# Eight-core perceiver block: query matrix first in the load queue, key product with its contraction outermost, first weight pieces held behind the last context half

## The chip, the cores and the metric

One Trainium2 chip. The same program runs on 8 of its cores, each on 8 of the 64 sequences of the batch. The metric is the device time of the slowest core, in microseconds (us).

## What is computed

The reference is one block of three residual parts, all in float32:

```python
x = x + xattn(layernorm(x), ctx)     # Q = LN(x) Wq + bq, K = ctx Wk + bk, softmax(Q K^T / sqrt(512)) @ ctx
x = x + attn(layernorm(x))           # 32 query heads, 8 key heads, 4-bit weights with group scales, rotary, causal
x = x + ffn(layernorm(x))            # gate, up, down with block-scaled fp6 inputs and fp4 weights
```

x is (64, 32, 512) and the context (64, 257, 512). The change is in the first part (called the head here) and in what is loaded and prepared beside it.

## The kernel before

Each core holds 8 sequences of 32 tokens, 256 tokens, as two tiles T = 0, 1 of 128 tokens (4 sequences each). Five engines run five hand-ordered instruction streams, tied by semaphores; within a stream everything runs in the order written, and a wait holds back all that stands behind it.

**Cross-attention.** The product Q Wk^T is formed once for the tokens, so that keys need no projection of their own. TensorE turns the normalised x (line 406), multiplies it with Wq (line 418, 32 matmuls; ScalarE evicts with the bias at line 1039), multiplies the result with Wk (line 426, 32 matmuls; ScalarE evicts at line 1044 into QP), and forms 16 narrow products with the key bias (line 431). `scores_x(T)` (line 440) takes QP against the transposed context THT. VectorE and ScalarE do the softmax (`softmax_x`, `exp_x`, `finish_x`). `turn_p` (lines 448, 449) turns the probabilities, `attend_last` (line 456) and `attend` (line 462) multiply them with the context. `attend(T)` runs over two halves h of 128 keys; the semaphore `ctx_in[T][h]` reaches 32 when both transfers of a half are in.

**From attention to the projections.** On VectorE `residual_x(T)` adds the result to x (line 781) and forms the layernorm statistics (lines 659 to 663). GpSimd takes the inverse root (`root(2+T)`, line 1187). VectorE normalises (`ln_apply(2+T, T)`, line 668). TensorE turns it (`turn_x1`, line 406), with filler matmuls (`stay_busy`, line 472) behind each turn. ScalarE writes the high half (line 1058), VectorE the low half (`x1_low`, line 787). The first projection matmul (line 499) needs both tiles' halves and the first weight piece.

**Weight pieces.** GpSimd issues the 4-bit weights as 20 pieces (`load_piece`, line 1191). VectorE takes the zero point off each (`zero_point(i)`, line 754). Pieces 0 and 1 are issued when `ctx_in[1][0]` is full. Pieces 2 and 3 are issued when feed-forward chunks 4 and 5 have landed. Ahead of them stand, in GpSimd's order, root(0) and root(1); root(2) and root(3) stand behind pieces 0 and 1.

**Feed-forward weights.** 12 chunks are loaded by SyncE (`load_ff`, line 349). ScalarE takes their sizes (`ff_sizes(c)`, line 1025), and VectorE quantises pairs of them in slices placed between other work (`ff_scales`, `ff_floor`, `ff_rounded`, `ff_capped` at line 726, `ff_last` at line 731). Chunks 4 and 5 are issued only when piece 0 has landed (`piece_in[0]`).

**The load queue.** SyncE issues, in this order: x, the constants, the scales, chunks 0 and 1, Wq, the biases, Wk, chunks 2 and 3, the transposed context of 8 sequences (line 361), the last context row, and the context in 8 transfers (line 359) ordered (T, h) = (0,0), (0,1), (1,0), (1,1), two for each.

**The projections.** From line 499 on, TensorE multiplies 24 units over 4 groups each, in skewed steps, and ScalarE scales each unit's bank between groups (line 1072). `ff_sizes(4)` stands in ScalarE's stream in step 1, `ff_sizes(5)` in step 2.

Of the kernel before, what the change touches and what calls it, by code (L numbers as in the profile page):

```python
# [27 lines left out]
P = 128  # L28
S = 32
D = 512  # L30
KC = D // P
# [59 lines left out]
def build(nc, x, ctx, ctx_t, wq_t, bq, wk, bk, pieces, s_qkv, s_o, ff, consts, out):  # L91
# [3 lines left out]
    QB = P // S  # L95
# [5 lines left out]
    with es:  # L101
# [55 lines left out]
        bqS, bkS = sm.take([KC]), sm.take([KC])  # L157
# [186 lines left out]
        @block.sync  # L344
        def _(sp):
            def load_ff(c):
                if c >= FF_SLOTS:
                    sp.wait_ge(ff_step, FF_STEPS * ((c - FF_SLOTS) // 2) + 12 + c % 2)
                sp.dma_start(FA[:, c % FF_SLOTS], ff[:, FF_CHUNK * c:FF_CHUNK * (c + 1)]).then_inc(ff_in[c % FF_SLOTS], 16)  # L349

            def turn_ff(c):
                dst = (WG[:, c // KC, c % KC].rearrange("p (f o) -> p f o", o=P) if c < 2 * KC else
                                                      WD[:, :, (c - 2 * KC) * P:(c - 2 * KC + 1) * P])
                sp.wait_ge(ff_step, FF_STEPS * (c // 2 + 1))
                sp.dma_start_transpose(dst, FM[:, c // 2, c % 2 * FF_CHUNK:(c % 2 + 1) * FF_CHUNK]).then_inc(ff_turned, 16)

            def load_ctx(T, h, half):
                b = QB * T + 2 * half
                sp.dma_start(CN[:, b:b + 2, h], ctx[b:b + 2, h * P:(h + 1) * P, :].rearrange("b p d -> p b d")).then_inc(ctx_in[T][h], 16)  # L359
            def load_keys(b):  # L360
                sp.dma_start(THT[:, b], ctx_t[b]).then_inc(keys_in[b // QB], 16)  # L361
            sp.dma_start(X[:], x.rearrange("(t p) d -> p t d", p=P)).then_inc(x_in, 16)
            sp.dma_start(CT[:], consts).then_inc(consts_in, 16)
            sp.dma_start(SQ[:], s_qkv).then_inc(scales_in, 16)
            sp.dma_start(SO[:], s_o).then_inc(scales_in, 16)
            load_ff(0)
            load_ff(1)
            sp.dma_start(WqT, wq_t.rearrange("(k p) d -> p k d", p=P)).then_inc(wq_in, 16)
            sp.dma_start(bqS, bq).then_inc(bias_in, 16)
            sp.dma_start(bkS, bk).then_inc(bias_in, 16)  # L370
            sp.dma_start(Wk, wk.rearrange("(k p) d -> p k d", p=P)).then_inc(wk_in, 16)
            load_ff(2)
            load_ff(3)
            for b in range(QB):
                load_keys(b)
            for b in range(QB, B):
                load_keys(b)
            sp.dma_start(CL[0:B], ctx[:, KH * P, :]).then_inc(last_in, 16)
            for T in range(NT):
                for h in range(KH):  # L380
                    load_ctx(T, h, 0)
                    load_ctx(T, h, 1)
            sp.wait_ge(piece_in[0], 16)
            load_ff(4)
            load_ff(5)
            sp.wait_ge(piece_in[2], 16)
            load_ff(6)
            load_ff(7)
            sp.wait_ge(piece_in[5], 16)
            for c in range(8, NFF):  # L390
                load_ff(c)
            sp.wait_ge(s_done, NT * PAIRS)
            for c in range(NFF):
                turn_ff(c)
            for T in range(NT):
                sp.wait_ge(y_ready, T + 1)
                sp.dma_start(out[T * P:(T + 1) * P, :], OUT[:, T]).then_inc(y_out[T], 16)
            for T in range(NT):
                sp.wait_ge(y_out[T], 16)

        @block.tensor
        def _(pe):
# [17 lines left out]
                mm.then_inc(qt_done, 1)  # L420
            pe.wait_ge(wk_in, 16)
            pe.wait_ge(bias_in, 32)
            pe.wait_ge(qt_ready, KC)
            for m in range(KC):
                for k in range(KC):
                    mm = pe.matmul(ps[:, 2 + m // 2, m % 2 * TOK:(m % 2 + 1) * TOK], Wk[:, k, m * P:(m + 1) * P], QT[:, k],
                                   start=(k == 0), stop=(k == KC - 1))
                mm.then_inc(qp_done, 1)
            for T in range(NT):
                for k in range(KC):  # L430
                    mm = pe.matmul(ps[:, QB_BANK, 400 + T:401 + T], QT[:, k, T * P:(T + 1) * P], bkS[:, k:k + 1],
# [2 lines left out]

            def scores_x(T):
                pe.wait_ge(keys_in[T], 16 * QB)
                pe.wait_ge(qp_ready, KC)
                for k in range(KC):
                    for j in range(QB):
                        mm = pe.matmul(ps[S * j:S * (j + 1), SX_BANK[T], 0:KEYS], QP[:, k, T * P + S * j:T * P + S * (j + 1)],  # L440
                                       THT[:, QB * T + j, k], start=(k == 0), stop=(k == KC - 1))
                mm.then_inc(sx_done, 1)
# [26 lines left out]
            def stay_busy(bank, n):  # L469

                for _ in range(n):
                    pe.matmul(ps[:, bank], FM[:, 0, 0:P], FM[:, 0, P:P + 512], start=True, stop=True)  # L472
# [7 lines left out]
            attend(1)  # L480
            pe.wait_ge(ff_step, FF_STEPS)
            turn_x1(0)
            stay_busy(2, 10)
            turn_x1(1)
            stay_busy(2, 6)

# [168 lines left out]
        def _(v):  # L655
# [9 lines left out]
            def ln_apply(n, T, done):  # L665
                k = n % 2
                v.wait_ge(ln_root, n + 1)
                v.tensor_scalar(XN[:, T], X[:, T], mv[:, k, 0:1], rstd[:, k], ALU.subtract, ALU.mult).then_inc(done, 1)  # L668
# [156 lines left out]
            ff_rounded(1)  # L825
            residual_x(0)
            ln_apply(2, 0, x1n_ready)
            residual_x(1)
            x1_low(0)
            ln_apply(3, 1, x1n_ready)  # L830
            zero_point(0)
            x1_low(1)
            ff_capped(1)
            zero_point(1)
            ff_last(1)


            def heads(ap):
# [181 lines left out]
        def _(act):  # L1020
# [9 lines left out]
                act.activation(xnT[:, :, T * P:(T + 1) * P], ps[:, 4 + T].rearrange("p (k c) -> p k c", k=KC),  # L1030
                               ACT.Copy).then_inc(xt_ready, 1)
            ff_sizes(0)
            ff_sizes(1)
            act.wait_ge(bias_in, 32)
            for m in range(KC):
                if m == 2:
                    ff_sizes(2)
                act.wait_ge(qt_done, m // 2 * 2 + 2)
                act.activation(QT[:, m], ps[:, m // 2, m % 2 * TOK:(m % 2 + 1) * TOK], ACT.Identity,
                               bias=bqS[:, m:m + 1]).then_inc(qt_ready, 1)  # L1040
            ff_sizes(3)
            for m in range(KC):
                act.wait_ge(qp_done, m // 2 * 2 + 2)
                act.activation(QP[:, m], ps[:, 2 + m // 2, m % 2 * TOK:(m % 2 + 1) * TOK], ACT.Copy).then_inc(qp_ready, 1)

            def exp_x(T):
# [136 lines left out]
        @block.gpsimd  # L1183
        def _(po):
            def root(n):
                po.wait_ge(ln_step, 3 * n + 3)
                po.tensor_tensor(rstd[:, n % 2], vare[:, n % 2], mhalf, ALU.pow).then_inc(ln_root, 1)

            def load_piece(i):

                po.dma_start(piece(i), pieces[i]).then_inc(piece_in[i % SLOTS], 16)  # L1191

            po.wait_ge(consts_in, 16)
            root(0)
            root(1)
            po.wait_ge(ctx_in[1][0], 32)
            load_piece(0)
            load_piece(1)
            root(2)
            root(3)  # L1200
            po.wait_ge(ff_in[0], 32)
            load_piece(2)
            po.wait_ge(ff_in[1], 32)
            load_piece(3)

            def load_after(i, u, g):

                po.wait_ge(h_done[u % BANKS], KC * (u // BANKS) + g + 1)
                load_piece(i)
            for u, i in LOAD_UNIT.items():  # L1210
                assert i < SLOTS or u >= 2 * (i - SLOTS) + KC + 1
                load_after(i, u, 0)
            load_after(17, UNITS - 1, 0)
            load_after(18, UNITS - 1, 1)
            load_after(19, UNITS - 1, KC - 1)
            root(4)
            po.wait_ge(x2_squares, 1)
            po.tensor_scalar(vare[:, 1], squares, 1.0 / D, LN_EPS, ALU.mult, ALU.add).then_inc(x2_var, 1)
            po.wait_ge(x2_var, 1)
            po.tensor_tensor(rstd[:, 1], vare[:, 1], mhalf, ALU.pow).then_inc(ln_root, 1)  # L1220

            def inter_scaled(T, ch):
                at, src, y8, _, _ = inter_part(T, ch)
                po.wait_ge(i_step, 3 * (3 * T + ch + 1))
                to_float8(po, y8, src, part_of(inv, T, ch)).then_inc(i_scaled, 1)

            def inter_back(T, ch):
                _, _, _, y8c, z = inter_part(T, ch)
                po.wait_ge(i_clip, 3 * T + ch + 1)
                scale_back(po, z, y8c, part_of(ebits, T, ch)).then_inc(i_ready, 1)  # L1230
            for n in range(3 * NT - 1):
                inter_scaled(*divmod(n, 3))
                if n >= 1:
                    inter_back(*divmod(n - 1, 3))
            inter_back(*divmod(3 * NT - 2, 3))
# [73 lines left out]
```

## Time and profile before

| what | us |
|---|---|
| times of three runs, sorted | 236.92, 239.04, 239.58 |
| median | 239.04 |
| span of the slowest core (5) in the profiled execution | 236.9 |
| spans of the eight cores | 228.0 to 236.9 |
| TensorE busy, VectorE busy, ScalarE busy on core 5 | 192.3, 190.5, 157.3 |

The profiled execution's own time is not marked among the three. Its span of 236.9 equals the lowest, 236.92, to a tenth, so next to nothing lies around the span. A time is set by whichever core ends last in that execution.

### The profile page before, as it was taken

Reading aid. Unit: us, or ns where it says so; the run is one execution under the profiler, and the core shown is the slowest. Engines: PE = TensorE matmul, PEld = TensorE weight load, DVE = VectorE, ACT = ScalarE, POOL = GpSimd, SP = SyncE. Lnnn points to the kernel's source line nnn. Section 1 sums busy time; section 2 is a strip of 40 time slices with the busy share of each in tenths; the row PEclk is TensorE's granted clock in tenths of the full one; section 3 lists DMA queues with packets and bytes.
Section 4 is the critical chain, followed back from the end, with each engine's and each line's share of the span. In section 5 each row is a group of like instructions: output and inputs, shape, how many; then the busy total and the mean of one; then the engine's idle time right before and its main releaser. Section 6 shows DMA issues by size and latency. Waiting matters only on the chain.

```text
span 236.9 us, 4321 instructions; the slowest of 8 cores (228.0 to 236.9 us)
## 1 busy us (share of the span) xinstructions
PE 192.3 (81%) x1667; PEld 122.0 (52%) x1667; DVE 190.5 (80%) x315; ACT 157.3 (66%) x375; POOL 26.3 (11%) x41
## 2 busy tenths in 40 slices
PE   0329899899668678987997978789989899999954
PEld 0218686315334455644675655467846577644421
DVE  0899981657649999999999987896699595698992
ACT  2231511302799998999879999884999499854321
POOL 0200000030110000000000112000000000021770
PEclk9999886877888888888688888686888589999999
DMA  5989999997599988199525876990999309000002
GB/s 147 268 298 297 345 326 328 332 192 158 165 166 216 194 176 235 27 201 214 89 35 89 145 104 121 138 176 6 167 203 174 69 0 125 0 1 3 0 0 89
DMA packets 27587, 35.62 MB, mean 150 GB/s; under 512 B 18472, under 2 KB 18856, under 8 KB 27568
## 3 DMA queue, kind: packets, MB, share of 16 engines
q1 hardware_dynamic: 24688, 24.87, 39.7%
q0 software_dynamic: 2880, 10.49, 27.3%
q8 instruction: 13, 0.21, 0.3%
q14 instruction: 6, 0.05, 0.1%
HBM read 40.99 MB, written 0.52 MB: 175 GB/s over the span
## 4 chain that ended last, share of the span: by engine, by line
PE 30%; ACT 28%; SPq 15%; DVE 14%; DMA 6%; issue 4%; POOL 1%; POOLq 1%; ACTq 0%; DVEq 0%
ACT ps L1072 16%; PE ps L576 8%; SPq L359 7%; PE ps L499 6%; DMA region<-ctx 6%; PE ps L472 5%; PE ps L527 4%; ACT region L1087 4%; ACT FT L1025 4%; SPq L361 3%; SPq L349 2%; PE ps L541 2%; ACT ps L1132 2%; DVE region L900 2%; DVE region L957 1%
## 5 line engine op out<-in xcount | busy, mean ns | idle before, releaser
L499 PE MATMUL ps<-lnT,WR 128*128 128x256 f16 x384 | 62.0, 308 | 16.2 <-ACT ps L1072 14.5
L1072 ACT ACTIVATE ps<-ps,RQ 128x256 f32<-128x256 f32 x144 | 59.8, 615 | 6.5 <-PE ps L499 6.5
L499 PEld LDWEIGHTS ps<-lnT,WR 128*128 128x128 f16 x384 | 35.5, 106 | 41.2 <-ACT ps L1072 31.6
L1132 ACT ACTIVATE ps<-ps,RO 128x256 f32<-128x256 f32 x98 | 37.3, 511 | 5.4 <-PE ps L576 5.1
L576 PE MATMUL ps<-region,WR 128*128 128x256 f16 x256 | 37.6, 306 | 2.8 <-DVE ps L927 1.5
L576 PEld LDWEIGHTS ps<-region,WR 128*128 128x128 f16 x256 | 25.8, 107 | 13.2 <-issue 5.4
L1191 POOL DMA_DIRECT2D WR<-pieces x20 | 11.5, 577 | 124.9 <-PE ps L499 78.9
L1087 ACT ACTIVATE region<-ps,SQ 128x256 f32<-128x256 f32 x48 | 24.4, 654 | 1.1 <-PE ps L499 1.1
L859 DVE TENSOR_TENSOR region<-region,CT 128x512 f32<-128x512 f32 x32 | 20.5, 682 | 1.5 <-ACT region L1087 1.4
L717 DVE TENSOR_TENSOR FI<-FA,FI 128x1408 f16<-128x1408 f32 x12 | 19.1, 1616 | 0.0
L1025 ACT ACTIVATE FT<-FA 128x1408 bf16<-128x1408 bf16 x12 | 18.0, 1500 | 0.5 <-DMA FA<-ff 0.5
L900 DVE TENSOR_TENSOR region<-ps,region 128x512 f16<-128x512 f32 x16 | 10.2, 681 | 5.5 <-ACT region L1103 5.4
L418 PE MATMUL ps<-region,WR 128*128 128x256 f32 x32 | 9.4, 466 | 5.8 <-DMA WR<-wq_t 5.8
L754 DVE TENSOR_SCALAR WR<-WR 128x2048 f16<-128x2048 bf16 x20 | 13.7, 684 | 0.0
L541 PE MATMUL ps<-region 32*128 32x128 f32 x128 | 11.6, 331 | 1.2 <-DVE region L900 1.2
L527 PE MATMUL ps<-region 64*32 64x128 f32 x512 | 11.9, 335 | 0.0
L541 PEld LDWEIGHTS ps<-region 32*128 32x128 f32 x128 | 9.8, 230 | 3.6 <-issue 3.6
L472 PE MATMUL ps<-FM 128*128 128x512 bf16 x45 | 11.5, 409 | 0.0
L418 PEld LDWEIGHTS ps<-region,WR 128*128 128x128 f32 x32 | 7.6, 241 | 7.6 <-DMA WR<-wq_t 6.2
L406 PE MATMUL ps<-CT,XN 128*128 128x128 f32 x16 | 3.8, 400 | 8.7 <-DVE XN L668 8.7
L1103 ACT ACTIVATE region<-ps 128x512 f16<-128x512 f32 x16 | 9.1, 652 | 2.4 <-PE ps L541 2.4
L608 PE MATMUL ps<-region 128*128 128x512 bf16 (+1 forms) x48 | 10.1, 357 | 0.7 <-DVE region L979 0.5
(118 smaller groups left out, 267.3 us busy)
## 6 DMA issues: line engine op xcount, KB each, us to landing
WR<-pieces POOLq DMA_DIRECT2D x20, 512.0 KB, 6.9
FA<-ff SPq DMA_DIRECT2D x12, 704.0 KB, 9.1
region<-ctx_t SPq DMA_DIRECT2D x8, 514.0 KB, 17.1
region<-ctx SPq DMA_DIRECT2D x8, 512.0 KB, 14.8
WR<-wq_t SPq DMA_DIRECT2D x1, 1024.0 KB, 12.8
WR<-wk SPq DMA_DIRECT2D x1, 1024.0 KB, 15.0
X<-x SPq DMA_DIRECT2D x1, 512.0 KB, 5.2
out<-region SPq DMA_DIRECT2D x2, 256.0 KB, 2.1
```

Of the source, the lines that this page charges most:

```text
L418: mm = pe.matmul(ps[:, m // 2, m % 2 * TOK:(m % 2 + 1) * TOK], WqT[:, k, m * P:(m + 1) * P], xnT[:, k], start=(k == 0), stop=(k == KC - 1))
L472: pe.matmul(ps[:, bank], FM[:, 0, 0:P], FM[:, 0, P:P + 512], start=True, stop=True)
L499: mm = pe.matmul(ps[:, PROJECT_BANK[b], m * TOK:(m + 1) * TOK], w, lnT[:, z, g], start=(g == 0 and m == 0 and z == 0), stop=(z == 1), skip ...
L527: mm = pe.matmul(ps[S * j:S * (j + 1), 3 + kv, q * P:(q + 1) * P], KR[at, z, b * S:(b + 1) * S], QR[at, p % 2, o, h, b * P:(b + 1) * P], s ...
L541: mm = pe.matmul(context_bank(j)[:, kv * REP:(kv + 1) * REP, q], V[at, p % 3, kv, q], PT[at, p % 2, kv, q], start=True, stop=True, tile_po ...
L576: mm = pe.matmul(ps[:, bank, n % 2 * TOK:(n % 2 + 1) * TOK], w, CX[:, z, h], start=(h < 2 and n % 2 == 0 and z == 0), stop=(z == 1), skip_ ...
L717: v.tensor_tensor(FI[:].bitcast(F16)[:, at_k], FA[:, (2 * c + k) % FF_SLOTS], FI[:, at_k], ALU.mult).then_inc(ff_step, 1)
L859: ins = v.tensor_tensor(dst, src, t.unsqueeze(2).to_broadcast([P, 2, B, S]), ALU.mult)
L1025: act.activation(FT[:, c % 2 * FF_CHUNK:(c % 2 + 1) * FF_CHUNK], FA[:, c % FF_SLOTS].bitcast(BF16).rearrange("p (n h) -> p n h", h=2)[:, : ...
L1072: ins = act.activation(at, at, ACT.Identity, scale=RQ[:, g, 2 * u + m:2 * u + m + 1])
L1087: ins = act.activation(dst[:, m], ps[:, PROJECT_BANK[b], m * TOK:(m + 1) * TOK], ACT.Identity, scale=SQ[:, KC - 1, 2 * u + m:2 * u + m + 1])
L1132: ins = act.activation(at, at, ACT.Identity, scale=RO[:, h, n:n + 1])
```

## The change

The query matrix and both biases go ahead of the scales and chunks 0 and 1. The keys of the first four sequences go ahead of chunks 2 and 3. The key product runs with the contraction index k outermost and starts on each k as its slice of Q is ready; its two bank semaphores are raised at the end. Scores wait for one slice of QP at a time. Filler behind the first turn is 8 matmuls, 10 before. On VectorE, `ff_capped(1)` goes ahead of `residual_x(1)`, and `ff_last(1)` ahead of `zero_point(1)`. On ScalarE the sizes of chunks 1 and 2 move by a few instructions. On GpSimd the wait ahead of pieces 0 and 1 is for `ctx_in[1][1]`, the last context half.

```diff
@@ SyncE, the load queue
             sp.dma_start(CT[:], consts).then_inc(consts_in, 16)
+            sp.dma_start(WqT, wq_t.rearrange("(k p) d -> p k d", p=P)).then_inc(wq_in, 16)
+            sp.dma_start(bqS, bq).then_inc(bias_in, 16)
+            sp.dma_start(bkS, bk).then_inc(bias_in, 16)
             sp.dma_start(SQ[:], s_qkv).then_inc(scales_in, 16)
             sp.dma_start(SO[:], s_o).then_inc(scales_in, 16)
             load_ff(0)
             load_ff(1)
-            sp.dma_start(WqT, wq_t.rearrange("(k p) d -> p k d", p=P)).then_inc(wq_in, 16)
-            sp.dma_start(bqS, bq).then_inc(bias_in, 16)
-            sp.dma_start(bkS, bk).then_inc(bias_in, 16)
             sp.dma_start(Wk, wk.rearrange("(k p) d -> p k d", p=P)).then_inc(wk_in, 16)
+            for b in range(QB):
+                load_keys(b)
             load_ff(2)
             load_ff(3)
-            for b in range(QB):
-                load_keys(b)
@@ TensorE
-            pe.wait_ge(qt_ready, KC)
-            for m in range(KC):
-                for k in range(KC):
+            for k in range(KC):
+                pe.wait_ge(qt_ready, k + 1)
+                for m in range(KC):
                     mm = pe.matmul(ps[:, 2 + m // 2, m % 2 * TOK:(m % 2 + 1) * TOK], Wk[:, k, m * P:(m + 1) * P], QT[:, k],
-                                   start=(k == 0), stop=(k == KC - 1))
-                mm.then_inc(qp_done, 1)
+                                   start=(k == 0 and m % 2 == 0), stop=(k == KC - 1), skip_group_check=True)
+                    if k == KC - 1 and m % 2 == 1:
+                        mm.then_inc(qp_done, 1)
...
                 pe.wait_ge(keys_in[T], 16 * QB)
-                pe.wait_ge(qp_ready, KC)
                 for k in range(KC):
+                    pe.wait_ge(qp_ready, k + 1)
...
             turn_x1(0)
-            stay_busy(2, 10)
+            stay_busy(2, 8)
@@ VectorE
             residual_x(0)
             ln_apply(2, 0, x1n_ready)
+            ff_capped(1)
             residual_x(1)
             x1_low(0)
             ln_apply(3, 1, x1n_ready)
             zero_point(0)
             x1_low(1)
-            ff_capped(1)
+            ff_last(1)
             zero_point(1)
-            ff_last(1)
@@ ScalarE
             ff_sizes(0)
-            ff_sizes(1)
             act.wait_ge(bias_in, 32)
             for m in range(KC):
                 if m == 2:
-                    ff_sizes(2)
+                    ff_sizes(1)
...
+            ff_sizes(2)
             ff_sizes(3)
             for m in range(KC):
-                act.wait_ge(qp_done, m // 2 * 2 + 2)
+                act.wait_ge(qp_done, m // 2 + 1)
@@ GpSimd
             root(1)
-            po.wait_ge(ctx_in[1][0], 32)
+            po.wait_ge(ctx_in[1][1], 32)
             load_piece(0)
             load_piece(1)
             root(2)
```

## Rows read from the trace of the kernel before

**Rows 1.** The page's fourth part, first line: shares of the chain that ended last
```profile
PE 30%; ACT 28%; SPq 15%; DVE 14%; DMA 6%; issue 4%; POOL 1%; POOLq 1%; ACTq 0%; DVEq 0%
```

**Rows 2.** Spans and granted clock by core
```profile
core 0: 234.3 us, clock 0.853
...
core 5: 236.9 us, clock 0.836
```

**Rows 3.** Chain that ended last, core 5: start us, us, what
```profile
37.84 13.66 DMA region<-ctx
...
51.54 1.83 PE ps L462 x8
```

**Rows 4.** Core 5 by stretch: us, busy of PE, PEld, DVE, ACT, POOL, clock, DMA, GB/s
```profile
15.00:47.50 32.50, 29.39 (x164) 20.93 (x168) 23.66 (x39) 7.81 (x18) 0.00 (x0) 0.84 0.99 326
...
48.00:49.00 1.00, 1.00 (x7) 0.33 (x2) 0.93 (x2) 0.00 (x0) 0.81 (x2) 0.81 0.53 154
```

**Rows 5.** Timeline of core 5: start us, us, engine, line, operation, count, idle before
```profile
47.53 1.29 POOL L1191 DMA_DIRECT2D WR<-pieces  x2 [38.58 <-DMA region<-ctx]
...
55.26 14.09 SPq L349 DMA_DIRECT2D FA<-ff  x4
...
62.25 0.58 POOL L1191 DMA_DIRECT2D WR<-pieces  x1 [6.31 <-DMA FA<-ff]
```

**Rows 6.** DMA issues by tensor: count, KB each, median us to landing
```profile
FA<-ff SPq DMA_DIRECT2D x12, 704.0 KB, 9.1
region<-ctx_t SPq DMA_DIRECT2D x8, 514.0 KB, 17.1
```

**Rows 7.** Timeline of core 5, query and key products up to the attention
```profile
10.74 0.60 ACT L1030 ACTIVATE region<-ps 128x512 f32<-128x512 f32 x1 [0.33 <-PE ps L406]
...
16.47 9.41 PE L418 MATMUL ps<-region,WR 128*128 128x256 f32 x32 [5.77 <-DMA WR<-wq_t]
...
26.91 8.66 PE L426 MATMUL ps<-region,WR 128*128 128x256 f32 x32 [1.02 <-ACT region L1039]
...
35.40 2.18 PE L431 MATMUL ps<-small,region 128*128 128x1 f32 x16
...
49.73 1.26 PE L462 MATMUL ps<-region 128*32 128x512 f32 x8
```

**Rows 8.** Timeline of core 6, the pieces, the root behind them, the last half
```profile
46.70 1.29 POOL L1191 DMA_DIRECT2D WR<-pieces  x2 [39.57 <-DMA region<-ctx]
48.01 0.56 POOL L1187 TENSOR_TENSOR small<-small,CT 128x1 f32<-128x1 f32 x1
48.61 0.55 DVE L668 TENSOR_SCALAR XN<-X,small 128x512 f32<-128x512 f32 x1 [2.32 <-POOL small L1187]
49.33 1.93 PE L462 MATMUL ps<-region 128*32 128x512 f32 x8 [1.25 <-DMA region<-ctx]
```

**Rows 9.** Timeline of core 5, from the second residual to the projections
```profile
53.43 0.75 DVE L781 SCALAR_TENSOR_TENSOR X<-ps,small,X 128x512 f32<-128x512 f32 x1 [1.71 <-PE ps L462]
...
55.98 0.55 DVE L668 TENSOR_SCALAR XN<-X,small 128x512 f32<-128x512 f32 x1
...
57.21 0.70 PE L406 MATMUL ps<-CT,XN 128*128 128x128 f32 x4
...
59.18 1.61 DVE L726 TENSOR_TENSOR FM<-FM,small 128x2816 bf16<-128x2816 bf16 x1
59.37 0.69 PE L499 MATMUL ps<-lnT,WR 128*128 128x256 f16 x4
...
63.20 1.39 ACT L1025 ACTIVATE FT<-FA 128x1408 bf16<-128x1408 bf16 x1
```

**Rows 10.** Timeline of core 0, the same stretch
```profile
51.10 1.26 PE L462 MATMUL ps<-region 128*32 128x512 f32 x8 [1.12 <-DMA region<-ctx]
52.43 0.75 DVE L781 SCALAR_TENSOR_TENSOR X<-ps,small,X 128x512 f32<-128x512 f32 x1 [1.28 <-PE ps L462]
...
57.79 0.68 PE L499 MATMUL ps<-lnT,WR 128*128 128x256 f16 x4
...
62.56 1.38 ACT L1025 ACTIVATE FT<-FA 128x1408 bf16<-128x1408 bf16 x1 [0.85 <-DMA FA<-ff]
```

## The prediction

> **What bounds the kernel now.** I read the page first. Its chain of the work that ended last is split between TensorE and ScalarE, with SyncE's issues and the landing of DMAs next [rows 1]: no single engine bounds the span. The spans by core come next [rows 2]: core 5 is the slowest, so the change is read there, and on cores 0 and 6 for comparison. The chain in order of time says what binds the head: SyncE's load queue, then 13.66 us of one context transfer, then at 51.54 the last eight attention matmuls of tile 1 [rows 3]. The table by stretch says why. From 15 to 47.5 us the DMA engines are 99% busy at 326 GB/s [rows 4]. So the head ends where its bytes end. I call t the moment at which the last context half has landed, 51.5 on core 5 [rows 3] and 51.1 on core 0 [rows 10]. From t on a short serial chain leads to the first projection matmul at 59.37 [rows 9]. What follows starts off that matmul, so I price the change as a shift of it.
>
> **The load order.** Wq passes two feed-forward chunks of 704 KB and two small scale tables. The chunks alone are 1.44 MB [rows 6], 4.4 us at 326 GB/s [rows 4]. The query product, which waited for Wq until 16.47, could start near 12. It also needs the turned tokens, ready at 10.74 + 0.60 = 11.3 [rows 7]. The keys of tile 0 (four transfers of 514 KB, 2.1 MB) pass two chunks: those keys land 4.4 us earlier, chunks 2 and 3 land 2.1 / 0.326 = 6.5 us later. No byte is added or removed ahead of the last context half, and its queue was full. For t the reordering is worth 0.
>
> **The key product.** Both forms have 32 matmuls, 8.66 us [rows 7]. The wait of 1.02 us for ScalarE ahead of them [rows 7] goes, as slice 0 of Q is long there. The four evictions of QP, two of which ran in mid-product, now all fall behind it. The 16 narrow matmuls of 2.18 us [rows 7] cover them. Earlier attention by 4 to 5 us in all, at most. On core 5 the first half of `attend(1)` ended at 49.73 + 1.26 = 50.99, only 0.5 us before the last half landed [rows 3, 7]. So an earlier attention removes almost nothing: the stall behind it is t. It is worth 0, and at most what a core gets that was late in compute. If chunks 2 and 3, now 6.5 us later, held ScalarE's evictions of QP, up to those 4 to 5 us would be lost again, and the cover of 0.5 us with them. I take 0 with bounds of -0.5 and +1.
>
> **Pieces behind the last half.** This has two sides. (a) In the old order pieces 0 and 1 were issued at 47.53 [rows 5], while the last context half was under way. Between 48 and 49 us the DMA share had already fallen to 0.53 [rows 4]: many of the 16 engines had run out of work, and the last half hung on the late ones. It was still moving, so t can't fall below 49.0 on core 5; the other end is 51.5, no gain. Core 6 had its last half 49.33 - 46.70 = 2.6 us after the one before [rows 8]; by that core 5 would reach 50.2. I take 50.8, between that and no change, and 0.2 of gain on core 0, so 50.9. (b) GpSimd's queue. The roots of both layernorms stand behind the pieces. Core 6 shows what that costs when tile 0 is early: GpSimd released at 46.70, both issues 1.29, root 0.56, and VectorE normalises tile 0 only at 48.61, having idled 2.32 us for it [rows 8]. That is 1.91 us behind the release. Now the release is t. So `ln_apply(2, 0)` starts at t + 1.91 and ends at t + 2.5, and behind it stands `ff_capped(1)`, 1.61 us [rows 9], newly ahead of `residual_x(1)`. The second residual then starts at t + 4.1 (with 0.04 us between instructions). It used to start at 53.43, t + 1.9 on core 5 [rows 3, 9], and at 52.43, t + 1.3 on core 0 [rows 10]. The move of `ff_capped(1)` looks free, as VectorE idled 1.71 us just ahead of the residual [rows 9]; it is not, because the late root eats that gap.
>
> The Trainium skill has a rule for side (a): in "DMA: Bandwidth & Descriptors", section "SWDGE vs HWDGE vs iDMA", each DMA engine takes its queues in turn, GpSimd's and SyncE's among them. By that rule the late engines, freed of the pieces, would finish the context sooner. Before, no stretch isolates it; the rule gives the first rival.
>
> **From the residual to the first projection.** On core 5 this took 59.37 - 53.43 = 5.94 [rows 9], but 0.6 of it was the second turn (57.21) stuck behind slow filler, though its input was written by 55.98 + 0.55 = 56.53 [rows 9]. On core 0 it took 57.79 - 52.43 = 5.36 [rows 10]. With the first turn relatively earlier and two fillers fewer I take 5.4. The first projection matmul then starts at t + 4.1 + 5.4 = t + 9.5. The pieces must keep up: on core 5 from issue to landing 55.26 - 47.53 = 7.7 us [rows 5]; `zero_point(0)` is due at t + 7.1 and needed at about t + 8.7, so 7.7 fits.
>
> **The sum.** Core 5: 50.8 + 9.5 = 60.3 against 59.37, +0.9. Core 0: 50.9 + 9.5 = 60.4 against 57.79, +2.6; there ScalarE had waited 0.85 us for chunk 4 [rows 10], which the later start now hides, so +1.75. Span of core 5: 236.9 + 0.9 = 237.8; core 0: 234.3 + 1.75 = 236.1 [rows 2]. Core 5 was the slowest partly because its head was late, and in other executions another core may be; the metric's shift lies between the two, and I take +1.4. The profiled execution would go from 236.9 to about 238.3, the median from 239.04 to 240.4, 0.6% slower. `ff_last(1)` for `ff_capped(1)` ahead of `zero_point(1)` exchanges two instructions of equal length: 0. Bounds of the sum: t at 49.0 gives 58.5, -0.9 on core 5; t at 51.5 with no gain gives 61.0, +1.6, and about +2.8 on core 0 if nothing there is hidden.
>
> **Rivals.** *First, the last half lands on clear engines (not slower).* Place: the tail of the context transfers. Price: t = 49.0, a start at 58.5, -0.9, so 238.1. It decides from t below 59.37 - 9.5 = 49.9 on. For it: the share of 0.53 at 48 to 49 [rows 4] and the 4.0 us that the last half took on core 5 against 2.6 on core 6 [rows 3, 5, 8]. Against: core 6 also had its pieces under way, and core 0 would need 48.3. *Second, the pieces become last.* Chunk 4 is issued when piece 0 lands and landed 62.25 - 55.26 = 7.0 us later [rows 5]. With the 7.7 above it lands at t + 14.7. ScalarE takes its sizes at 63.20 - 59.37 = 3.8 us behind the first projection [rows 9], which is t + 13.3. The stall is 1.4, total 241.8. For it: core 0 waited there already [rows 10]. Against: the 7.7 us includes the shared tail, which goes. *Third, no effect:* what is late in the head is taken up later, in waits of ScalarE or in the clock; 239.0. For it: the shares by engine are even [rows 1]. Against: everything behind the head is released by it in turn. *Fourth, inside the forecast,* the earlier attention is hidden anyway, as I hold; where a core was late in compute it gives up to 0.5 us.
>
> **How the numbers follow.** A measurement of this kernel tells about 1% from no change, so the bounds are 236.65 and 241.43. Forecast (240.4): 50%, of it 0.01 faster, 0.37 within, 0.12 slower. First rival (238.1): 16%, 0.06 faster, 0.10 within. Second (241.8): 20%, 0.07 within, 0.13 slower. Third (239.0): 14%, 0.01 faster, 0.11 within, 0.02 slower. Together: faster 0.08, within 1% 0.65, slower 0.27. The range is 237.6 to 242.8: the low end is the first rival less the 0.5 us of compute, the high end the second plus 1.0 us for a core whose t does not improve. The forecast alone spans 239.1 to 241.9.
>
> **What would show it.** Right: VectorE's second `ln_apply` group (tile 0) waits for GpSimd's root, 1.9 us behind the piece issues; line 726 stands between it and the second line 781; that residual starts 4.1 us behind the last wait for context and no longer waits for TensorE; the query product starts at 11 to 12.5; the first line 499 comes at 60 to 61 on most cores. Wrong: the last half lands before 49.9; or tile 0's root runs ahead of the pieces; or ScalarE's line 1025 for chunk 4 waits for its DMA for over 1 us; or the attention of tile 0 is still late, so that the earlier query product has been lost to chunks 2 and 3.

## The result, and the profile after

The changed kernel takes 240.62 us (median of 15 runs, 239.06 to 243.33) against 239.04 us. The ratio is 1.0096, with a 95% interval from 1.0068 to 1.0125. It is slower by about 1%, and clear of no change. Ratios compare only executions in which neither group of four cores ran long at a lower clock; the profile of b_load_order is of one that did.

The chain that ended last has nearly the same mix as before [rows 1]:

```profile
ACT 28%; PE 28%; SPq 16%; DVE 14%; DMA 5%; issue 5%; POOL 2%; POOLq 1%; ACTq 0%; DVEq 0%
```

The slowest core is another one [rows 2]. Spans by core of the changed kernel:

```profile
core 0: 235.1 us, clock 0.949
core 1: 240.3 us, clock 0.914
...
core 5: 236.5 us, clock 0.935
```

That execution's time was 242.1 us, 1.8 us more than its longest span. The distance is 1.7 to 1.8 us in every execution of these kernels for which both are known. So something does lie around the span, and the equality that was read off the kernel before was an accident: its profiled execution must have taken about 238.7 us.

The chain of core 1 in order of time (start, us, what) shows what has joined it against [rows 3]:

```profile
40.77 12.68 DMA region<-ctx
...
53.75 0.74 POOL WR L1192
54.49 0.00 issue
54.49 0.54 POOL WR L1192
...
55.05 0.58 POOL small L1188
...
55.66 0.56 DVE XN L669
```

The last context transfer ends at 53.4, and next on the chain come two DMA issues of GpSimd, its root, and VectorE's normalisation of tile 0. None of these was on the chain of core 5 before. Core 0's timeline shows the same stretch on a core without the late landing (line numbers are one higher than before):

```profile
50.62 1.29 POOL L1192 DMA_DIRECT2D WR<-pieces  x2 [41.28 <-DMA region<-ctx]
51.93 0.57 POOL L1188 TENSOR_TENSOR small<-small,CT 128x1 f32<-128x1 f32 x1
52.53 0.55 DVE L669 TENSOR_SCALAR XN<-X,small 128x512 f32<-128x512 f32 x1 [1.58 <-POOL small L1188]
52.99 1.62 DVE L727 TENSOR_TENSOR FM<-FM,small 128x2816 bf16<-128x2816 bf16 x1
...
54.53 0.74 DVE L782 SCALAR_TENSOR_TENSOR X<-ps,small,X 128x512 f32<-128x512 f32 x1
...
59.79 0.60 PE L500 MATMUL ps<-lnT,WR 128*128 128x256 f16 x4 [0.17 <-issue]
```

Read against [rows 10]: the release at 50.62 is t. Tile 0 is normalised at t + 1.9, `ff_capped(1)` (line 727) follows at once, the second residual (line 782) starts at t + 3.9 and waits for nothing but VectorE, and the first projection starts at t + 9.2, 2.0 us later than before. Core 2 shows a second thing:

```profile
59.70 0.69 DVE L755 TENSOR_SCALAR WR<-WR 128x2048 f16<-128x2048 bf16 x1 [0.63 <-DMA WR<-pieces]
61.24 0.60 PE L500 MATMUL ps<-lnT,WR 128*128 128x256 f16 x4 [0.16 <-issue]
...
65.93 1.38 ACT L1026 ACTIVATE FT<-FA 128x1408 bf16<-128x1408 bf16 x1 [0.94 <-DMA FA<-ff]
```

There `zero_point(0)` waits for piece 0 and ScalarE waits for chunk 4.

The experiments are read by one table: means over the eight cores of each kernel's profiled execution, taken from the timelines (us). "Release" is the start of GpSimd's first piece issue, which is t wherever it waits for the last half. GpSimd reads t about 0.25 us later than TensorE does, as core 1 of b_late_pieces shows:

```profile
53.65 1.86 PE L462 MATMUL ps<-region 128*32 128x512 f32 x8 [0.91 <-DMA region<-ctx]
53.90 1.29 POOL L1191 DMA_DIRECT2D WR<-pieces  x2 [45.72 <-DMA region<-ctx]
```

In the kernel before, six cores have a wait of TensorE for the last half. It ends at 49.3 to 51.5, 50.6 on average, which is 50.9 as GpSimd reads it.

"Chunk 4" is the start of ScalarE's fifth line 1025 (or 1026), counted from the first projection. Unstalled it is 3.6 to 3.8. The two profiles of the changed kernel differ in more than t: the mean granted clock over the cores is 0.930 in the first and 0.879 in the second (0.872 in the kernel before).

| kernel | release | second residual, from release | first projection | chunk 4 | ratio to before (95%) |
|---|---|---|---|---|---|
| before | 47.8 | | 57.9 | 4.0 | 1 |
| changed | 51.9 | 3.9 | 61.2 | 4.0 | 1.0096 (1.0068 to 1.0125) |
| changed, again | 50.5 | 4.0 | 59.9 | 4.0 | 1.0079 (1.0051 to 1.0107) |
| a_root_first | 51.3 | 2.1 | 59.3 | 4.8 | 1.0107 (1.0070 to 1.0145) |
| a_capped_back | 50.8 | 2.9 | 59.4 | 4.3 | 1.0093 (1.0056 to 1.0129) |
| b_late_pieces | 51.3 | 2.8 | 60.3 | 4.1 | 1.0127 (1.0070 to 1.0185) |
| b_late_root_first | 51.1 | 1.5 | 59.3 | 4.6 | 1.0109 (1.0077 to 1.0140) |
| a_early_pieces | 47.9 | | 58.9 | 3.9 | 1.0018 (0.9988 to 1.0047) |
| a_early_capped | 47.8 | | 58.0 | 3.9 | 0.9949 (0.9903 to 0.9994) |
| b_earlier_pieces | 44.2 | | 63.3 | 3.7 | 1.0130 (1.0092 to 1.0169) |

### The profile page after: what moved, and what is told of

Its sections match the earlier page's. It is cut to its first block, busy times and chain, and to the rows that moved or that the text cites. A ratio compares the mean times of both kernels' runs of the same rounds, so it can differ in the third digit from the quotient of the medians.

```text
span 240.3 us, 4317 instructions; the slowest of 8 cores (231.9 to 240.3 us)
## 1 busy us (share of the span) xinstructions
PE 179.8 (75%) x1665; PEld 115.9 (48%) x1665; DVE 190.2 (79%) x315; ACT 157.2 (65%) x375; POOL 26.7 (11%) x41
## 4 chain that ended last, share of the span: by engine, by line
ACT 28%; PE 28%; SPq 16%; DVE 14%; DMA 5%; issue 5%; POOL 2%; POOLq 1%; ACTq 0%; DVEq 0%
ACT ps L1073 16%; PE ps L577 8%; SPq L359 7%; DMA region<-ctx 5%; PE ps L500 5%; PE ps L473 5%; ACT region L1088 5%; SPq L361 4%; PE ps L528 4%; ACT FT L1026 3%; SPq L349 2%; ACT ps L1133 2%; DVE region L901 2%; PE ps L542 2%; DVE region L958 1%
## 5 line engine op out<-in xcount | busy, mean ns | idle before, releaser
L500 PE MATMUL ps<-lnT,WR 128*128 128x256 f16 x384 | 54.8, 280 | 22.7 <-ACT ps L1073 18.4
L500 PEld LDWEIGHTS ps<-lnT,WR 128*128 128x128 f16 x384 | 33.2, 100 | 43.1 <-ACT ps L1073 35.9
L577 PE MATMUL ps<-region,WR 128*128 128x256 f16 x256 | 35.2, 290 | 4.7 <-ACT ps L1133 2.3
L577 PEld LDWEIGHTS ps<-region,WR 128*128 128x128 f16 x256 | 24.6, 103 | 14.1 <-issue 7.2
L1192 POOL DMA_DIRECT2D WR<-pieces x20 | 12.0, 598 | 132.0 <-PE ps L500 76.9
L679 DVE TENSOR_SCALAR FM<-FT 128x2816 uint16<-128x2816 uint16 x6 | 5.3, 889 | 8.9 <-ACT FT L1026 8.9
L441 PE MATMUL ps<-region 128*32 128x257 f32 x64 | 7.3, 635 | 6.3 <-ACT region L1045 4.8
L473 PE MATMUL ps<-FM 128*128 128x512 bf16 x43 | 12.0, 434 | 0.0
L542 PE MATMUL ps<-region 32*128 32x128 f32 x128 | 10.2, 302 | 1.8 <-DVE region L901 1.8
L542 PEld LDWEIGHTS ps<-region 32*128 32x128 f32 x128 | 8.6, 203 | 3.8 <-issue 3.8
## 6 DMA issues: line engine op xcount, KB each, us to landing
region<-ctx_t SPq DMA_DIRECT2D x8, 514.0 KB, 16.3
```

Of the source, the lines that this page charges most:

```text
L500: mm = pe.matmul(ps[:, PROJECT_BANK[b], m * TOK:(m + 1) * TOK], w, lnT[:, z, g], start=(g == 0 and m == 0 and z == 0), stop=(z == 1), skip ...
L542: mm = pe.matmul(context_bank(j)[:, kv * REP:(kv + 1) * REP, q], V[at, p % 3, kv, q], PT[at, p % 2, kv, q], start=True, stop=True, tile_po ...
L577: mm = pe.matmul(ps[:, bank, n % 2 * TOK:(n % 2 + 1) * TOK], w, CX[:, z, h], start=(h < 2 and n % 2 == 0 and z == 0), stop=(z == 1), skip_ ...
```

## The experiments

**a_root_first.** The root ahead of the pieces, in the changed kernel.

```diff
-            po.wait_ge(ctx_in[1][1], 32)
-            load_piece(0)
-            load_piece(1)
-            root(2)
+            root(2)
+            po.wait_ge(ctx_in[1][1], 32)
+            load_piece(0)
+            load_piece(1)
```

> The changed kernel with one move: GpSimd takes root(2) ahead of its wait for the last context half, not behind pieces 0 and 1. My theory (the late root plus ff_capped(1) in front of the second residual costs about 2 us): tile 0 is normalised before the last half lands, ff_capped(1) falls into the gap, the second residual starts 2.0 us behind the landing instead of 4.1, the first projection about 2.1 us earlier than in the changed kernel; 238.5 us, 0.991 of the changed kernel. Rival (the loss is that the last half itself lands later, by the new load order): the residual follows the landing as here, the landing is where it was, and the time stays within 0.5 us of the changed kernel, 240.6.

Measured: 240.46 us, ratio 1.0107. The residual did move from t + 3.9 to t + 2.1, as expected. The first projection moved from t + 9.3 to t + 8.0 on average, and not by the 2.1 us expected. The time did not move at all. Core 4's timeline says why:

```profile
51.84 1.62 DVE L727 TENSOR_TENSOR FM<-FM,small 128x2816 bf16<-128x2816 bf16 x1
54.08 0.75 DVE L782 SCALAR_TENSOR_TENSOR X<-ps,small,X 128x512 f32<-128x512 f32 x1 [0.63 <-PE ps L463]
...
58.54 0.69 DVE L755 TENSOR_SCALAR WR<-WR 128x2048 f16<-128x2048 bf16 x1 [1.34 <-DMA WR<-pieces]
59.15 0.68 DVE L788 TENSOR_TENSOR lnT<-ps,lnT 128x512 f16<-128x512 f32 x1
...
59.93 0.60 PE L500 MATMUL ps<-lnT,WR 128*128 128x256 f16 x4 [0.73 <-DVE lnT L788]
...
65.43 1.38 ACT L1026 ACTIVATE FT<-FA 128x1408 bf16<-128x1408 bf16 x1 [1.74 <-DMA FA<-ff]
```

Piece 0 now gates the start, 1.4 us ahead of the first projection on six of eight cores, and chunk 4 comes 5.5 us behind it here. The late root was a real delay with a second one right behind it. My expectation of 238.5 us missed: the claim that root and `ff_capped(1)` were the loss fell. Its rival had the time right, but had the residual stay where it was.

**a_early_pieces.** The changed kernel with the old wait.

```diff
-            po.wait_ge(ctx_in[1][1], 32)
+            po.wait_ge(ctx_in[1][0], 32)
```

> The changed kernel with pieces 0 and 1 issued at the half before the last again, all else kept. My theory: root(2) is then free about 1.3 us behind that half, ff_capped(1) is over before or just as the last half's matmuls end, the second residual starts at landing + 2.0 to 2.5; pieces land 2 to 3 us earlier; 238.5 us. Rival A (the DMA engines take the queues in turn, pieces hold up the last half): the last half lands up to 0.9 us later than in the changed kernel and half of the gain is lost; 239.3. Rival B (new load order is the loss): 240.6.

Measured: 238.54 us, 1.0018. This one word gives nearly all back, as expected. The head is not back where it was: the first projection comes at 58.9 on average, 1.0 us later than before. On seven of eight cores the second residual follows `ff_capped(1)` without a wait, as on core 5:

```profile
52.02 1.62 DVE L727 TENSOR_TENSOR FM<-FM,small 128x2816 bf16<-128x2816 bf16 x1
53.56 0.74 DVE L782 SCALAR_TENSOR_TENSOR X<-ps,small,X 128x512 f32<-128x512 f32 x1
```

**a_capped_back.** VectorE's old order in the changed kernel.

```diff
             ln_apply(2, 0, x1n_ready)
-            ff_capped(1)
             residual_x(1)
...
             x1_low(1)
-            ff_last(1)
+            ff_capped(1)
             zero_point(1)
+            ff_last(1)
```

> The changed kernel with VectorE's order of before: ff_capped(1) behind x1_low(1), then zero_point(1), then ff_last(1). My theory: the second residual starts 2.5 us behind the landing instead of 4.1, the first projection 1.6 us earlier; 239.0 us. Rival (root alone sets it, or the loss lies in the load order): within 0.4 us of the changed kernel, 240.4.

Measured: 239.92 us, 1.0093. The residual moved 1.0 us forward, to t + 2.9, and not the 1.6 us expected; on two cores it came as late as t + 4.1 and t + 4.5, where the attention matmuls themselves ran long. The ratio is not told apart from the changed kernel's, so the 239.0 us that I had expected missed.

**b_late_pieces.** The kernel before with the new wait alone.

```diff
-            po.wait_ge(ctx_in[1][0], 32)
+            po.wait_ge(ctx_in[1][1], 32)
```

> The kernel before with one edit: GpSimd waits for the last context half ahead of pieces 0 and 1. GpSimd's release then marks the landing on every core in the old load order. My theory: landing at 50.3 to 51 on average, tile 0 normalised at landing + 1.9, second residual at landing + 2.5 (before: + 1.3 to + 1.9), first projection about 0.8 us later than before; 239.8 us. Rival (pieces in the queue held up the last half): landing at 49.5 or earlier and the time at or below before, 238.6. If the landing is near 51.9, as in the changed kernel, the load order has no part in it.

Measured: 240.98 us, 1.0127: the whole loss, from one wait, and more than I had expected. The last half lands at 51.3 on average in the old order and at 50.5 to 51.9 (four profiles of three kernels, mean 51.1) in the new one. No part of the load order in t can be seen, and keeping the pieces out of the way did not bring t forward: it was 50.9 in the kernel before.

**b_late_root_first.** Late pieces without the late root, in the kernel before.

```diff
-            po.wait_ge(ctx_in[1][0], 32)
-            load_piece(0)
-            load_piece(1)
-            root(2)
+            root(2)
+            po.wait_ge(ctx_in[1][1], 32)
+            load_piece(0)
+            load_piece(1)
```

> The kernel before with pieces 0 and 1 behind the last context half, but root(2) ahead of that wait: late pieces without a late root. Theory now (the landing of piece 0 and, through it, of chunk 4 binds by itself): the first projection is held by zero_point(0) at piece 0's landing + 1.4 us on most cores, 58.5 to 59.5 on average, and ScalarE waits 0.5 to 1.5 us more for chunk 4; together 1.5 to 2.3 us behind before, ratio 1.007 to 1.010. My first theory (the late root is what costs): the time of before, ratio 1.000 to 1.003.

Measured: 241.27 us, 1.0109, just above the new theory's price; the first theory is excluded, as the interval begins at 1.0077. On its slowest core (7):

```profile
51.34 1.29 POOL L1191 DMA_DIRECT2D WR<-pieces  x2
51.43 0.55 DVE L668 TENSOR_SCALAR XN<-X,small 128x512 f32<-128x512 f32 x1 [0.66 <-POOL small L1187]
52.38 0.75 DVE L781 SCALAR_TENSOR_TENSOR X<-ps,small,X 128x512 f32<-128x512 f32 x1 [0.41 <-PE ps L462]
...
58.41 0.69 DVE L754 TENSOR_SCALAR WR<-WR 128x2048 f16<-128x2048 bf16 x1 [2.92 <-DMA WR<-pieces]
59.81 0.69 PE L499 MATMUL ps<-lnT,WR 128*128 128x256 f16 x4 [1.94 <-DVE lnT L787]
...
65.02 1.38 ACT L1025 ACTIVATE FT<-FA 128x1408 bf16<-128x1408 bf16 x1 [1.28 <-DMA FA<-ff]
```

The residual is as early as it can be, and `zero_point(0)` then idles 2.92 us for the piece. From the table, the sizes of chunk 4 start at release + first projection's distance + the fourth column: t + 12.8 in a_root_first (59.3 + 4.8 - 51.3) and in b_late_root_first (59.3 + 4.6 - 51.1), t + 13.3 and t + 13.4 in the two profiles of the changed kernel, t + 13.1 in b_late_pieces. In the kernel before it is 57.9 + 4.0 = 61.9, which with its t of 50.9 is t + 11.0. So of the 2.3 to 2.4 us by which the changed kernel is later, the landing of the pieces alone makes about 1.8, and root and `ff_capped(1)` add about 0.5 on top of it. These are differences of single profiles, in which t alone varies by over 1 us.

The other path can be read in the first profile of the changed kernel. On the five cores where nothing waits for a piece or for chunk 4, the sizes of chunk 4 start at t + 12.8 to t + 13.3, by way of root and `ff_capped(1)` alone. So either path by itself keeps most of the delay. For the pieces a run shows it; no run has a late root with early pieces, so for the root it is read from these rows only.

**b_earlier_pieces.** One half earlier still.

```diff
-            po.wait_ge(ctx_in[1][0], 32)
+            po.wait_ge(ctx_in[0][1], 32)
```

> The kernel before with pieces 0 and 1 issued one context half earlier still, at ctx_in[0][1]. Theory (no gain in when the pieces are issued once they are in time; contention moves bytes only): pieces take 5 to 6 us of the engines ahead of the last half, the last half lands 2 to 4 us later, first projection as much later, 240.5 us, ratio 1.01. Rival (piece landing alone sets the head, the queues do not disturb one another): faster than before, ratio 0.995, since chunk 4 is no longer waited for on any core.

Measured: 242.20 us, 1.0130. Here the queues do disturb one another. Core 1:

```profile
44.07 1.29 POOL L1191 DMA_DIRECT2D WR<-pieces  x2 [35.34 <-DMA region<-ctx]
...
57.41 1.94 PE L462 MATMUL ps<-region 128*32 128x512 f32 x8 [8.30 <-DMA region<-ctx]
```

The last half landed at 53.2 to 57.4 (eight waits of TensorE, mean 55.3), 4.7 us later than the 50.6 of the kernel before. The engines were busy all that time, at about half the 326 GB/s of the head. Core 1, by stretch:

```profile
51.00:52.00 1.00, 0.00 (x0) 0.00 (x0) 0.00 (x0) 0.00 (x0) 0.00 (x0) 0.50 1.07 170
```

The first projection comes 5.4 us later, yet the time grows by only 1.3%, 3.1 us. Of the three places tried for the wait, `ctx_in[1][0]` is the best: there the pieces come up just as the context runs out.

**a_early_capped.** The edits of a_early_pieces and a_capped_back together: load order, key product, filler and ScalarE's order of the change alone.

```diff
-            po.wait_ge(ctx_in[1][1], 32)
+            po.wait_ge(ctx_in[1][0], 32)
...
-            ff_capped(1)
             residual_x(1)
...
-            ff_last(1)
+            ff_capped(1)
             zero_point(1)
+            ff_last(1)
```

> The changed kernel with both GpSimd's wait and VectorE's order of before: the new load order, the key product with k outermost and the shorter filler alone. Theory now (the late pieces, with the root and ff_capped(1) behind them, are the whole loss; load order and key product are worth nothing): the last half lands at 51 to 51.5 as in both orders, the first projection 57.6 to 58.2 on average, the time that of the kernel before within 0.6 us, ratio 0.998 to 1.002. Rival (the new load order costs too, since the evictions of QP wait for chunks 2 and 3): ratio 1.004 or more, second residual late with tile 0's first. Second rival (the early query product pays once the rest is out of the way): ratio 0.996 or less.

Measured: 237.77 us, 0.9949. It lies in the second rival's range, a little faster than before; the interval of 0.9903 to 0.9994 doesn't exclude the theory's 0.998. Against a_early_pieces the first projection comes 0.9 us earlier, so `ff_capped(1)` ahead of the residual delays the head, once the pieces are in time. The ratios point the same way, but their intervals touch and the two ran on different chips. Here TensorE's clock showed something. Core 0 by stretch, and `attend(0)` in its timeline:

```profile
39.00:41.00 2.00, 0.00 (x0) 0.00 (x0) 1.26 (x6) 0.60 (x2) 0.00 (x0) 0.81 1.03 343
41.00:45.00 4.00, 3.31 (x8) 1.10 (x8) 3.19 (x7) 1.02 (x4) 0.00 (x0) 0.61 1.01 295
45.00:48.70 3.70, 3.70 (x18) 0.70 (x17) 1.11 (x1) 0.53 (x2) 0.79 (x2) 0.50 0.81 282
...
45.03 3.64 PE L463 MATMUL ps<-region 128*32 128x512 f32 x16
```

TensorE had nothing to do from 39 to 41. Its granted clock was still 0.81 there, fell in the next stretch, and was 0.50 from 45 on, which is the lower of its two levels (1.2 GHz). The 16 matmuls that take 2.31 us on six of eight cores before took 3.64.

**a_filler.** a_early_capped with filler in that gap.

```diff
             scores_x(1)
+            pe.wait_ge(ff_step, FF_STEPS)
+            stay_busy(2, 7)
             turn_p(0)
```

> a_early_capped (ratio 0.9949) with seven filler matmuls on TensorE between scores_x(1) and turn_p(0), where it stood idle for 2 us and its granted clock then fell to 0.50, so that the 16 matmuls of attend(0) took 3.64 us against 2.31 in the kernel before. Theory (the idle stretch opened by the early scores is what lowers the clock, and tile 0's attention pays for it): attend(0) takes 2.31 us on most cores, residual 0 comes about 1.3 us earlier; the first projection, bound by the landing of the last half on half of the cores, 0.3 to 0.7 us earlier; ratio 0.991 to 0.995. Rival (the clock falls whatever TensorE does there): attend(0) stays at 3 to 3.6 us, ratio 0.995 to 0.998.

Measured: 237.76 us, 0.9968 (0.9940 to 0.9997). `attend(0)` takes 1.92 or 2.31 us on six cores, 3.08 and 3.64 on two; its mean falls from 3.30 to 2.48. The first projection comes at 57.6, 0.5 us earlier. The time doesn't show it: the ratio is not told apart from that of a_early_capped, and lies above the 0.991 to 0.995 that I had expected. Core 2 in the timeline:

```profile
40.40 1.75 PE L473 MATMUL ps<-FM 128*128 128x512 bf16 x6 [0.21 <-issue]
...
44.98 2.31 PE L463 MATMUL ps<-region 128*32 128x512 f32 x16
```

**a_attn_first.** a_early_capped with chunks 2 and 3 out of the attention's way.

```diff
@@ ScalarE @@
-            ff_sizes(2)
-            ff_sizes(3)
             for m in range(KC):
                 act.wait_ge(qp_done, m // 2 + 1)
...
+            ff_sizes(2)
+            ff_sizes(3)
@@ VectorE @@
-            ff_scales(1)
-            ff_floor(1)
             v.wait_ge(qb_done, 1)
...
             finish_x(0)
+            ff_scales(1)
             softmax_x(1)
             finish_x(1)
+            ff_floor(1)
```

> a_early_capped with the sizes of chunks 2 and 3 behind the evictions of QP on ScalarE, and on VectorE the key bias copy and tile 0's softmax ahead of ff_scales(1), ff_floor(1) behind tile 1's softmax. It tests the step that chunks 2 and 3 hold the attention back. Theory: scores of tile 0 start near 30 us instead of 32.4 to 33.6, turn_p(0) follows scores_x(1) at 39 instead of 41; but tile 1's scores still wait for its keys and the head ends with the last half, so the time changes by under 0.5 us against a_early_capped, ratio 0.992 to 0.997. Rival (the attention chain is what bounds the head once the pieces are early): ratio 0.990 or less.

Measured: 238.12 us, 0.9985 (0.9949 to 1.0022). Tile 0's scores start at 29.9 instead of 32.5 on average, and TensorE then waits for tile 1's keys. Core 0:

```profile
29.25 1.95 PE L441 MATMUL ps<-region 128*32 128x257 f32 x32
...
37.58 3.65 PE L441 MATMUL ps<-region 128*32 128x257 f32 x32 [6.38 <-DMA region<-ctx_t]
```

An earlier start of the scores buys nothing; the time was a little above the range that I had given.

**b_load_order.** SyncE's new order alone, in the kernel before.

```diff
+            sp.dma_start(WqT, wq_t.rearrange("(k p) d -> p k d", p=P)).then_inc(wq_in, 16)
...
             load_ff(0)
             load_ff(1)
-            sp.dma_start(WqT, wq_t.rearrange("(k p) d -> p k d", p=P)).then_inc(wq_in, 16)
...
-            load_ff(2)
-            load_ff(3)
             for b in range(QB):
                 load_keys(b)
+            load_ff(2)
+            load_ff(3)
```

> The kernel before with SyncE's new order alone: Wq ahead of the scales and chunks 0 and 1, keys of tile 0 ahead of chunks 2 and 3. Theory (no byte moves past the last half, so the landing and the first projection stay): ratio 0.996 to 1.003, query product at 11 to 12, scores of tile 0 at 33 to 35. Rival (the earlier query product is what gives a_early_capped its 0.5%): 0.993 to 0.996. Second rival (without the new key product ScalarE's and TensorE's waits for chunks cost more): 1.004 or more.

Measured: 243.35 us, 1.0225 (1.0165 to 1.0286). Theory and first rival fell. The second rival, 1.004 or more, holds, with a loss far larger than its bound. Core 4:

```profile
28.06 1.38 ACT L1025 ACTIVATE FT<-FA 128x1408 bf16<-128x1408 bf16 x1 [9.19 <-DVE FI L717]
29.35 0.82 ACT L1039 ACTIVATE region<-ps,small 128x256 f32<-128x256 f32 x2
30.31 9.14 PE L426 MATMUL ps<-region,WR 128*128 128x256 f32 x32 [10.79 <-ACT region L1039]
```

In the old stream `ff_sizes(2)` stands between the two halves of Q's evictions. Before, ScalarE reached it at 22.0 to 23.5 and chunk 2 was there, save for a wait of 0.46 us on one core. Now chunk 2 lands near 28 (on this core the profile names VectorE, which was at other work; on the other seven it names the chunk's DMA, with waits of 8.8 to 10.0 us). So the key product waited 10.79 us. The small move of ScalarE's sizes in the diff, to which the prediction gave no price, makes the load order harmless. The kernel of a_old_key, below, has the same load order and the same key product as this one, and differs from it in ScalarE's order, in two fillers and in the wait by slices; its ratio is 1.0019.

**a_old_key.** a_early_capped with the key product of before (contraction innermost, `qp_done` counted once per output chunk).

```diff
-            for k in range(KC):
-                pe.wait_ge(qt_ready, k + 1)
-                for m in range(KC):
+            pe.wait_ge(qt_ready, KC)
+            for m in range(KC):
+                for k in range(KC):
...
-                act.wait_ge(qp_done, m // 2 + 1)
+                act.wait_ge(qp_done, m // 2 * 2 + 2)
```

> a_early_capped (ratio 0.9949) with the key product of before: m outermost, waiting for all four slices of Q, four bank semaphores. Theory (the key product's form is worth nothing, as the scores wait for the evictions behind chunks 2 and 3 in both forms): scores of tile 0 still at 32 to 34 us, tile 0's attention at 44 to 46, ratio 0.993 to 0.998. Rival (the k-outermost form is what gives the 0.5%): ratio 0.999 or more, scores of tile 0 over 1 us later.

Measured: 237.24 us against 236.98 for the kernel before on the same chip, 1.0019 (0.9989 to 1.0050). Tile 0's scores start at 32.7 against 32.5, so the form of the key product does not move them, as the theory says. Yet the ratio is the rival's. It ran on another chip than a_early_capped, one that granted both kernels a mean clock of 0.93, against 0.87 to 0.88 there. Half a per cent between two chips can't be settled here: whether the k-outermost form is worth 0.5% stays open.

**a_again.** The changed kernel, unedited.

> The changed kernel once more, unedited, beside these on the same chip: ratio 1.008 to 1.013 to the kernel before, last half landing at 51 to 52 on average, first projection at 60.5 to 61.3. If the landing is again near 51.9 and that of the old order near 51.2, the new load order costs 0.5 us or more; if it is 51.3, it costs nothing.

Measured: 240.55 us, 1.0079. The last half lands at 50.5 and the first projection comes at 59.9, both a little earlier than expected. With 51.9 in the first profile, t varies by over 1 us between executions of one kernel, more than any effect of the order on it.

## Why the prediction was right, and where it was not

- **Time.** 240.4 forecast, 240.62 measured; ratio 1.006 forecast, 1.0096 measured. The size was under-forecast by a third of a per cent. That the number came out is partly luck: the delay through root and `ff_capped(1)` was right, but taking it away does not give the time back, as a second path stands beside it; and the shift was measured from two cores that stood for the others badly.
- **First projection at t + 9.5.** It is t + 9.3 (61.2 - 51.9) and t + 9.5 in the second profile. The residual at t + 4.1 is t + 3.9 and t + 4.0. The terms 1.91, 0.55 and 1.61 stand as read from core 6 [rows 8] and core 5 [rows 9].
- **t at 50.8.** Wrong in its reasoning. Keeping the pieces behind the last half freed nothing: as GpSimd reads it, t was 51.1 on average in six profiles with the late release and 50.9 before. The ceiling of "no gain" was the right end. The share of 0.53 [rows 4] was read rightly as engines that had run out, but not every core's last half had the pieces beside it. On core 5 they had begun (share 0.98 from 49 to 50, at 158 GB/s). On core 7 the engines stood idle (share 0.01), with the pieces not yet begun, and the last half landed no sooner than the average:

```profile
50.00:51.00 1.00, 0.41 (x4) 0.20 (x8) 0.55 (x1) 0.00 (x0) 0.04 (x1) 0.50 0.01 2
...
50.59 1.93 PE L462 MATMUL ps<-region 128*32 128x512 f32 x8 [1.10 <-DMA region<-ctx]
```

  Why it lands so late there stays open. The Trainium skill's rule in "DMA: Bandwidth & Descriptors", "SWDGE vs HWDGE vs iDMA", that each DMA engine takes its queues in turn, fits b_earlier_pieces, where t moves by 4.7 us, and had little to act on in the kernel before: the pieces' packets came up when the context was nearly over.
- **Which path costs.** The step that failed, in a forecast whose time was right, is the treatment of the pieces' landing as a rival of 20% beside the root. They are two paths side by side. Up to the sizes of chunk 4, the changed kernel's path through root and `ff_capped(1)` takes t + 9.3 and 4.0 more, so t + 13.3; with that path cleared, the one through piece 0 and chunk 4 still takes t + 12.8. The second alone is about 1.8 us of the loss. Of the 1.4 us that this rival had ScalarE wait for chunk 4, 0.9 appears, on two cores of eight.
- **Earlier attention.** "Worth 0" is not contradicted, though the interval of a_early_capped leaves room for up to 1% of gain; that of a_old_key leaves 0.1%. There are more reasons for it than were given. Tile 0's scores started at 33.9 against 36.5, not 4 to 5 us earlier, as ScalarE waited for chunks 2 and 3 (on core 1 for 11.19 us, and TensorE 4.79 for it):

```profile
32.55 1.38 ACT L1026 ACTIVATE FT<-FA 128x1408 bf16<-128x1408 bf16 x1 [11.19 <-DMA FA<-ff]
...
35.51 1.19 ACT L1045 ACTIVATE region<-ps 128x256 f32<-128x256 f32 x4
...
36.02 3.66 PE L441 MATMUL ps<-region 128*32 128x257 f32 x32 [4.79 <-ACT region L1045]
```

  This was named as a bound. The clock was not. `attend(0)` kept TensorE busy for 2.9 and 3.5 us on average in the two profiles, 2.3 before.
- **Query product.** 11.4 on average, against 16.3 before; 12 was forecast.
- **Core 0's hidden stall.** Right: its wait of 0.85 us for chunk 4 [rows 10] is gone in the profile after.
- **The shift of the metric.** The forecast put the first projection at 60.3 and 60.4; it came at 61.2 and 59.9 on average in the two profiles. What was off is where it came from. Core 5's 59.37 was 1.5 us behind the mean of 57.9, so its +0.9 was too little for the others: over the eight cores the shift is 3.3 and 2.0 us, against +1.4. That the time follows this shift one for one was assumed, and does not hold in general: 5.4 us cost 3.1 in b_earlier_pieces, and 1.0 us cost 0.4, within the noise, in a_early_pieces. Where the rest is taken up was not looked into; the third rival named ScalarE's waits and the clock.

## What to carry to other kernels

A wait that orders one queue behind another also holds back everything behind it on its engine: count the small instructions there, then count who waits for the transfers themselves, as a chain of its own. When two late chains end within a microsecond of each other, undoing one shows nothing; the test has to take each away with the other absent, which was done here for the pieces and not for the root. Where a transfer's issue time is a free choice, try it on both sides: in the kernel before, one context half earlier costs 1.3% by contention, and one half later 1.3% by lateness.

## What had not been expected of the hardware

TensorE's clock took back part of an earlier start. On core 0 of a_early_capped TensorE was idle for 2 us at 39 to 41, and its granted clock was down to 0.50 in the stretch from 45 to 48.7, where the 16 matmuls of `attend(0)` took 3.64 us and not 2.31; seven fillers in the gap restored 2.31 or less on six cores. And the landing of the same transfers, in an unedited kernel, differed by 1.5 us on average between two executions (51.94 and 50.46), which may have been on two chips, and by 3.1 us between the cores of one (50.6 to 53.8). And an engine's last bytes are not the landing: on core 7 of the kernel before, the share of the DMA engines was 0.01 in the microsecond in which the last half landed.
